# Scores computed in both orientations and a column-tiled attention product, in a two-layer transformer decoder

### What does this kernel compute?

```python
def _L0_xattn_ref(query, key, value, Wq, bq, Wk, bk, Wv, bv, Wo, bo):
    q = query @ Wq.T + bq        # k and v alike, from the context; then split into 16 heads of 8
    ...
    scores = jnp.einsum('bhqd,bhkd->bhqk', q, k) / jnp.sqrt(jnp.float32(dk))
    attn = jax.nn.softmax(scores, axis=-1)
    out = jnp.einsum('bhqk,bhkd->bhqd', attn, v)
    out = out.transpose(0, 2, 1, 3).reshape(B, S, D)
    return out @ Wo.T + bo
...
x = x + _L0_xattn_ref(_layernorm(x, axis=-1), ctx_1024, ctx_1024, ...)
x = x + _L0_ffn_ref(_layernorm(x, axis=-1), ...)
x = x + _L1_attn_ref(_layernorm(x, axis=-1), ...)
x = x + _L1_xattn_ref(_layernorm(x, axis=-1), ctx_1024, ctx_1024, mask_BxSxS2_ik1, ...)
```

### What was edited?

The scores of a tile are computed twice. One iteration computes them with queries on the partitions, and VectorE takes the maxima from them. These are transposed on TensorE and copied by ScalarE; in the next iteration the scores are computed again with keys on the partitions, and eight further matmuls with a constant selector (-1) subtract the maxima in PSUM. One group of matmuls, a visit, holds the first scores of tile t+3 and the second scores of tile t+2. ScalarE exponentiates the second scores straight from PSUM, and the probabilities need no transpose.

The product with the values takes 32 columns of a zero-padded value tile as weights and writes 32 partitions of its output, with 64 probability columns streaming; eight matmuls against blocks of ones give the denominators, already spread over 128 columns. VectorE takes a reciprocal of 128x128 and multiplies once, and the output needs no transpose. The value projection becomes eight column-tiled matmuls. The product and the denominators are issued at the start of the TensorE iteration, ahead of the visit. The layer norm's scaling moves from ScalarE to VectorE, the mask is expanded to 128x256, and rows, rings and banks are renumbered to fit.

```diff
+    for b in range(2):
+        for g in range(NPQ):
+            c[p % QUARTER == NPQ * b + g, C_SEL + P * b + S * g:C_SEL + P * b + S * g + S] = -1.0
+    for g in range(NPQ):
+        for h2 in range(2):
+            first = C_OZ + QROWS * h2 + 2 * HD * g + HD * h2
+            c[S * g:S * g + S, first:first + HD] = 1.0
...
+        vz = [sb(f"vz{i}", [P, 8, VCOLS]) for i in range(RING)]
+        pt = [sb(f"pt{i}", [P, 4, 2, 2, S]) for i in range(2)]
+        mx = sb("mx", [P, 4, QUARTER])
+        rden = sb("rden", [P, P])
+        ot = [sb(f"ot{i}", [P, P]) for i in range(2)]
...
-                    def subtract(hf):
-                        dve.wait_ge(s["max_done"], 2 * t + 7 + hf)
-                        wait(dve, s["pt_done"], 2 * t + 3 + hf)
-                        nc.vector.tensor_tensor(
-                            pr[(r + 3) % 2][:, 512 * hf:512 * hf + 512].rearrange("p (j c x) -> p j c x", j=2, x=S), scores_of(hf),
-                            mx[:, 8 * hf:8 * hf + 8].rearrange("p (j c) -> p j c", j=2).unsqueeze(3).broadcast_to([P, 2, 4, S]),
-                            ALU.subtract).then_inc(s["sub_done"], 1)
...
+                    if live(t + 3):
+                        dve.wait_ge(s["visit_done"], visits(t, seg, span))
+                        wait(dve, s["mt_done"], t + 3)
+                        largest(0)
+                        if live(t + 2):
+                            dve.wait_ge(s["exp_done"], 2 * t + 5)
+                        largest(1)
...
+                    if live(t + 1):
+                        dve.wait_ge(s["av_done"], t + 2)
+                        nc.vector.reciprocal(rden[:, :], ps_o[:, P:2 * P]).then_inc(s["rden"], 1)
...
+                    if live(t + 1):
+                        dve.wait_ge(s["rden"], t + 2)
+                        wait(dve, s["y_done"], t)
+                        nc.vector.tensor_tensor(ot[(r + 1) % 2][:, :], ps_o[:, 0:P], rden[:, :], ALU.mult).then_inc(s["norm_done"], 1)
...
+                        nc.scalar.activation(pt[r % 2][:, 2 * hf:2 * hf + 2, :, :, :].rearrange("p j b h q -> p j (b h q)"),
+                                             ps_s[:, 2 * hf:2 * hf + 2, 256:512], ACT.Exp).then_inc(s["exp_done"], 1)
...
+                    if live(t + 2):
+                        act.wait_ge(s["visit_done"], visits(t, seg, span))
+                        wait(act, s["av_done"], t + 1)
+                        exponentials(1)
+                        if live(t + 3):
+                            act.wait_ge(s["max_done"], 2 * t + 7)
+                        exponentials(0)
...
+                    if live(t + 3):
+                        act.wait_ge(s["mt_done"], t + 4)
+                        lo, hi = min(lo, MT), RT
...
+                        nc.scalar.activation(xcts[r % 2][:, lo:hi], ps_m[:, lo:hi], ACT.Copy).then_inc(s["xct_sb"], 1)
...
+                    if live(t + 1):
+                        pe.wait_ge(s["exp_done"], 2 * t + 4)
+                        pe.wait_ge(s["v_sb"], 2 * t + 4)
+                        wait(pe, s["norm_done"], t + 1)
+                        p_in, v_in = pt[(r + 1) % 2], vz[(r + 1) % RING]
+                        for b in range(2):
+                            for h2 in range(2):
+                                for j in range(4):
+                                    nc.tensor.matmul(ps_o[QUARTER * j:QUARTER * j + QUARTER, S * b:S * b + S],
+                                                     v_in[:, 4 * b + j, QROWS * h2:QROWS * h2 + QROWS], p_in[:, j, b, h2, :],
+                                                     start=h2 == 0, stop=h2 == 1)
+                        for h2 in range(2):
+                            for j in range(4):
+                                last = nc.tensor.matmul(
+                                    ps_o[QUARTER * j:QUARTER * j + QUARTER, P:2 * P].rearrange("p (b q) -> p b q", b=2),
+                                    k.const[:, C_OZ + QROWS * h2:C_OZ + QROWS * h2 + QROWS], p_in[:, j, :, h2, :],
+                                    start=h2 == 0, stop=h2 == 1)
+                        last.then_inc(s["av_done"], 1)
+                    new, old = live(t + 3), live(t + 2)
+                    if new:
                         pe.wait_ge(s["km_done"], t + 4)
                         pe.wait_ge(s["q_sb"], 2 * t + 8)
+                        wait(pe, s["max_done"], 2 * t + 6)
+                    if old:
+                        pe.wait_ge(s["xct_sb"], copies(t - 1, seg, span))
+                    if new or old:
+                        wait(pe, s["exp_done"], 2 * t + 4)
+                    new_mask = new and at(t + 3, seg).mask_in is not None
+                    old_mask = old and at(t + 2, seg).mask_in is not None
+                    if new_mask:
+                        pe.wait_ge(s["mb"], n + 4)
+                        score_mask(True, True)
+                    if old_mask:
+                        score_mask(not new_mask, False)
+                    if new:
                         for b in range(2):
                             for j in range(4):
                                 rows = slice(QUARTER * j, QUARTER * j + QUARTER)
                                 last = nc.tensor.matmul(
+                                    ps_s[:, j, P * b:P * b + P], qm[(r + 3) % RING][rows, b, :, :].rearrange("p h c -> p (h c)"),
+                                    km[(r + 3) % RING][rows, b, :, :].rearrange("p g c -> p (g c)"),
+                                    start=b == 0 and not new_mask and not old_mask, stop=b == 1 and not old)
+                    if old:
+                        for b in range(2):
+                            for j in range(4):
+                                rows = slice(QUARTER * j, QUARTER * j + QUARTER)
+                                nc.tensor.matmul(
+                                    ps_s[:, j, 256 + P * b:256 + P * b + P],
+                                    km[(r + 2) % RING][rows, b, :, :].rearrange("p g c -> p (g c)"),
+                                    qm[(r + 2) % RING][rows, b, :, :].rearrange("p h c -> p (h c)"),
+                                    start=b == 0 and not new and not old_mask, stop=False)
+                        for b in range(2):
+                            for j in range(4):
+                                rows = slice(QUARTER * j, QUARTER * j + QUARTER)
+                                last = nc.tensor.matmul(
+                                    ps_s[:, j, 256 + P * b:256 + P * b + P], k.const[rows, C_SEL + P * b:C_SEL + P * b + P],
+                                    xcts[(r + 1) % 2][rows, MT:MT + P], start=False, stop=b == 1)
+                    if new or old:
+                        last.then_inc(s["visit_done"], 1)
...
+                        for b in range(2):
+                            for c in range(4):
+                                rows = slice(QUARTER * c, QUARTER * c + QUARTER)
+                                first = kv + S * b + QUARTER * (c % 2)
+                                nc.tensor.matmul(
+                                    ps_j[rows, 2 * P + S * b:2 * P + S * b + S].rearrange("p (j d) -> p j d", j=4),
+                                    xct[:, first:first + QUARTER],
+                                    w[:, 2, :].rearrange("p (j g d) -> p j g d", j=4, g=NPQ)[:, :, c // 2, :], start=True, stop=True)
...
+                    if live(t + 3):
+                        pe.wait_ge(s["max_done"], 2 * t + 8)
+                        nc.tensor.transpose(ps_m[:, MT:MT + P], mx[:, :, :].rearrange("p j c -> p (j c)"), ident
+                                            ).then_inc(s["mt_done"], 1)
```

More of the change, by code:

```diff
@@ L24 @@
 RING = 4
-VW = 2 * HD + 1
-VPAD = 96 - 2 * VW
+LEAD = 7
+QROWS = NPQ * 2 * HD
+VCOLS = 2 * (QROWS + HD)
 F = 512
@@ L695, in tile_of, with later, copies, visits @@
             return t - nt * (min(max(t // nt, 0), len(segs) - 1) if seg is None else seg)
+        def later(seg, span):
+            return int(span[0] > 0 if seg is None else seg > 0)
+        def copies(t, seg, span):
+            return t + LEAD + 3 * later(seg, span)
+        def visits(t, seg, span):
+            return t + 4 + later(seg, span)
         def routed(t, seg):
@@ L713, in loop @@
                         body(turn * GROUP + (first + u), (first + u) % GROUP, None, seg, None)
[L714 to L718, removed]
+                some(first + GROUP * turns, end, (0, nt) if seg == 0 else (nt, total))
+            some(-LEAD, 1, (0, nt))
+            loop(1, nt - LEAD, 0)
+            for i in range(LEAD):
+                some(nt - LEAD + i, nt - LEAD + 1 + i, (0, nt))
                 middle(i - 7, (i - 7) % RING)
-            for t in range(-1, 1):
-                middle(t, t % RING)
+            middle(0, 0)
             turns = (nt - 8) // RING
@@ L725, in run @@
                     middle(turn * RING + (1 + u), (1 + u) % RING)
-            for t in range(1 + RING * turns, nt - 6):
```

(155 more changed lines are left out.)

210 lines of the change are left out of this document (70 added, 140 removed).

### What does the profiler show before the change?

How to read it: one execution, slowest core, us unless ns; L and a number is a source line. 1 busy time by engine, 2 the same in 40 slices (tenths; PEclk the granted TensorE clock), 3 DMA queues, 4 the chain that set the end, 5 groups by cost and what they waited for, 6 DMA issues and landing times.

```text
span 1710.4 us, 52144 instructions
## 1 busy us (share of the span) xinstructions
PE 1570.4 (92%) x13851; PEld 1321.3 (77%) x13852; DVE 1309.9 (77%) x4216; ACT 1318.0 (77%) x3583; POOL 831.0 (49%) x2450
## 2 busy tenths in 40 slices
PE   6997599999998999998999999999999999399997
PEld 4775488888885444447888888888888888299997
DVE  5887588888886788876888888889999999344443
ACT  6996599999996787778989989999999998223332
POOL 3552344444442434334444444456888787534443
PEclk9999599999999999998999999999999999699999
DMA  7990000000000000000000000011111111278775
GB/s 200 405 398 21 12 14 13 13 12 12 14 13 1 1 0 0 0 0 2 2 0 0 0 0 0 13 27 26 38 36 39 38 37 33 72 200 232 230 228 150
DMA packets 85216, 108.28 MB, mean 63 GB/s; under 512 B 33682, under 2 KB 62501, under 8 KB 85102
## 3 DMA queue, kind: packets, MB, share of 16 engines
q1 hardware_dynamic: 80494, 98.01, 18.8%
q0 software_dynamic: 4320, 8.53, 1.4%
q10 hardware_dynamic: 288, 0.34, 0.1%
HBM read 63.18 MB, written 44.12 MB: 63 GB/s over the span
## 4 chain that ended last, share of the span: by engine, by line
PE 42%; ACT 21%; issue 12%; DVE 7%; POOL 4%; ACTq 1%; DMA 1%; DVEq 0%; SPq 0%; POOLq 0%
PE sx_ps_pt L1082 7%; ACT sx_pr L996 7%; PE sx_ps_o L1180 6%; PE sx_ps_s L1494 4%; PE sx_ps_s L1498 4%; ACT sx_qm L1036 3%; PE sx_ps_j L1155 3%; ACT sx_xn L1059 3%; ACT sx_vb L1041 3%; PE sx_ps_m L1121 3%; PE sx_ps_j L1157 3%; PE sx_ps_j L1156 3%; PE sx_ps_s L1109 2%; PE sx_ps_o L1506 2%; PE sx_ps_pt L1506 2%
## 5 line engine op out<-in xcount | busy, mean ns | idle before, releaser
L1180 PE MATMUL sx_ps_o<-sx_vb,sx_pt 128*128 128x96 f32 (+1 forms) x3072 | 366.0, 273 | 0.0
L1180 PEld LDWEIGHTS sx_ps_o<-sx_vb,sx_pt 128*128 128x128 f32 x3072 | 360.5, 193 | 0.0
L803 DVE TENSOR_REDUCE sx_mx<-sx_ps_s 128x8 f32<-128x512 f32 x384 | 247.3, 686 | 14.6 <-PE sx_ps_s L1109 8.8
L1001 ACT ACTIVATE sx_pt<-sx_ps_pt 128x512 f32<-128x512 f32 x384 | 229.3, 597 | 30.6 <-PE sx_ps_pt L1082 18.4
L809 DVE TENSOR_TENSOR sx_pr<-sx_ps_s,sx_mx 128x512 f32<-128x512 f32 x384 | 245.5, 679 | 2.8 <-PE sx_ps_pt L1082 2.7
L1082 PE MATMUL sx_ps_pt<-const_sb,sx_pr 128*128 128x128 f32 x1536 | 242.7, 281 | 2.1 <-ACT sx_pt L1001 2.1
L401 POOL TENSOR_TENSOR sx_ln_ve<-sx_ln_mv,sx_ln_eps 128x1 f32<-128x1 f32 x192 | 35.9, 187 | 394.4 <-DVE sx_ln_mv L394 385.0
L996 ACT ACTIVATE sx_pr<-sx_pr 128x512 f32<-128x512 f32 x384 | 221.0, 622 | 4.8 <-DVE sx_pr L809 0.3
L1082 PEld LDWEIGHTS sx_ps_pt<-const_sb,sx_pr 128*128 128x128 f32 x1536 | 172.0, 142 | 25.5 <-issue 2.8
L837 DVE TENSOR_TENSOR sx_on<-sx_ps_o,sx_ri 64x64 f32<-64x64 f32 x768 | 170.7, 222 | 20.2 <-DVE sx_ln_st L825 1.6
L1354 PE MATMUL sx_ps_s<-w1t,ffn_xdt 128*128 128x512 f32 x384 | 175.2, 592 | 0.0
(11 more groups left out here) (248 smaller groups left out, 3729.3 us busy)
## 6 DMA issues: line engine op xcount, KB each, us to landing
exp_w1b<-in_L_ffn_w_dram SPq DMA_DIRECT2D x71, 512.0 KB, 3.9
x_sorted<-no_row SPq DMA_DIRECT2D x1, 34320.0 KB, 95.8
sx_cn<-in_ctx_dram SPq DMA_DIRECT2D x128, 64.0 KB, 1.8
exp_xg<-x_sorted SPq DMA_DIRECT2D x71, 66.0 KB, 2.6
sx_mi<-in_mask_BxSxS_ik_dram SPq DMA_DIRECT2D x128, 32.0 KB
out_dram<-exp_y,exp_token POOLq DMA_INDIRECT x71
x_sorted<-x_sb,place POOLq DMA_INDIRECT x64, 2.6
x_sb<-in_x_dram SPq DMA_DIRECT2D x1, 512.0 KB, 5.0
```

Source lines behind the costliest of these rows:

```text
L803: nc.vector.tensor_reduce(mx[:, 8 * hf:8 * hf + 8].rearrange("p (j c) -> p j c", j=2), scores_of(hf), axis=AX.X, op=ALU.max).then_inc(s["m ...
L1001: nc.scalar.activation(pt[:, 512 * hf:512 * hf + 512], ps_pt[:, :], ACT.Copy).then_inc(s["pt_sb"], 1)
L1180: last = nc.tensor.matmul(ps_o[:, 2 * VW * i:2 * VW * i + width], pt[:, P * i:P * i + P], vb[(r + 1) % RING][:, 2 * VW * i:2 * VW * i + wi ...
```

### How long did it take before?

| | |
|---|---|
| median of 3 runs | 1712.95 us (1710.88 to 1714.29) |
| span of the profiled execution | 1710.4 us |
| TensorE matmul busy | 1570.4 us (92%) |
| TensorE weight load busy | 1321.3 us (77%) |
| VectorE busy | 1309.9 us (77%) |
| ScalarE busy | 1318.0 us (77%) |
| GpSimd busy | 831.0 us (49%) |
| chain that ended last | PE 42%, ACT 21%, issue 12%, DVE 7%, POOL 4% |

### What did the forecast say?

A new loop through VectorE's normalisation was to bound the kernel: 2.0 + 1.29 + 0.95 + 0.29 + 0.28 + 0.15 + 1.6 = 6.55 us. Charging 1.1 us over 192 iterations adds about 215 us, giving 1930 us, range 1770 to 2050.

### What happened to the run time?

Slower: a run takes 8.7% more time than it did.

The changed kernel takes 1861.76 us as a median of 4 runs (1860.69 to 1863.93), against 1712.16 us before: a ratio of 1.0871, 95% interval 1.0855 to 1.0886. It is 149.6 us slower. The profiled execution took 1863.93 us, its span is 1862.1 us.

The account below looks back on a forecast made before the run.

Parts of the forecast that it names:

- The reciprocal: On VectorE, the reciprocal grows from 16 to 128 elements, at 6 ns an element, to about 0.95 us.
- Maxima: On VectorE, both maxima of a visit come before the normalisation and take 1.29 us of the loop.
- statistics: The statistics add 0.29 us to the loop.
- multiplication: The multiplication that normalises the tile on VectorE adds 0.28 us to the loop.
- 0.15 us of handovers: Handovers within the loop of product, visit and normalisation add 0.15 us.
- forecast loop: The next tile's product waits for normalisation, which VectorE does only after both maxima; one round takes 6.55 us.
- TensorE's share: TensorE's part of the loop: a visit of about 2.0 us, and product with denominators at 1.6 us.
- The visit of 24 matmuls: On TensorE, 24 matmuls at 0.73 us for eight take about 2.0 us, since the ends overlap.
- product and denominators: On TensorE, 16 column-tiled product matmuls and eight for the denominators, at 0.04 us a pass, take 1.5 to 1.9 us.
- the charge of 1.1 us: Average added time per iteration over all segments; 192 iterations give about 215 us.
- first segment's iterations were longer: The other two segments start from longer iterations than the middle one's 5.03 us, so the average charge is 1.1 us.
- strongest way to the other side: Tiles stream fully in parallel and the wide reciprocal costs 0.3 us: loop 4.6 us, kernel 1640 us; faster had chance 0.15.

### Why was the prediction right, and where its sum was not?

**Direction and cause.** The prediction said slower, since VectorE would normalise a tile only behind the maxima of the next visit (the group of score matmuls), and the next product with the values waits for that. This is the main cause of the measured 149.6 us: with the reciprocal and the multiplication moved ahead of the maxima, and the layer norm's aggregation behind the residual addition, the kernel took 1707.24 us instead of 1861.76, 154.5 us less, with every matmul of the change kept. A plain iteration (one without a turn of the loop) fell from 5.5 to 4.6 us, and the product's wait for the normalised tile, 128.5 us in all, vanished. This cause makes the kernel slower by itself: with the second cause taken away instead, by loops of four iterations, it still took 1801.84 us, 89.7 us more than before. The second cause, which the prediction did not have, is worth 59.9 us.

**The terms of the loop.** The reciprocal was put at 0.95 us from two narrow operations 50 ns apart at eight elements; it took 0.94. Maxima (1.29 forecast, 1.32 to the reciprocal's start), statistics (0.29, measured 0.23) and multiplication (0.28, measured 0.29) held. The prediction cited no row for its 0.15 us of handovers; the changed kernel's trace has 0.15 us from the end of the multiplication to the next product. The terms of the forecast loop add up to 6.56 us, not the 6.55 written. The Trainium skill, page "VectorE: DVE Perf Modes", section "First, the fixed hardware budget", has the reciprocal run an iterative divide with a repeat count of 8. The trace agrees in so far as 940 ns for 128 elements is over three times the 290 ns of a multiplication of the same shape; that the repeats are the reason, no run here shows.

**The mis-sized terms.** TensorE's share was put too high. The visit of 24 matmuls was forecast at 2.0 us and takes 1.68 from its start to the maxima; product and denominators were forecast at about 1.6 us and take 1.03. The forecast charged each pass of a column tile the 0.04 us of the row-tiled scores; the 32 passes of the product take 0.48 us, 0.015 each. So the loop was forecast at 6.55 us an iteration and takes about 5.5, and the charge of 1.1 us on each of 192 iterations was too large: plain iterations rose by 0.4 us in the first segment (5.1 to 5.5), 0.5 in the second (5.0 to 5.5) and 0.6 in the third (345.4 and 383.8 us over 63 iterations are 5.5 and 6.1). The prediction also held that the first segment's iterations were longer than the second's before; its plain ones hardly were (5.06 against 5.04 us).

**The step that was missing.** The prediction counted matmuls by their time only, not as instructions. The changed loop body of eight iterations has 1,920 matmuls and weight loads, where the one before had about 800 (1,979 matmuls in 200 us of 5.05 us iterations are 50 an iteration, and as many loads). At each turn TensorE waited up to 4 us for instructions, its granted clock fell, and the next iteration ran mostly at the lower level of 1.2 GHz (granted clock 0.56 over 8.9 us). With loops of four iterations, twice the turns and half the body, no iteration was long and the kernel took 1801.84 us, 59.9 us less. The Trainium skill, page "Runtime: NRT & Kernel Launch", section "Instruction fetch mechanics", gives TensorE's instruction memory as 2,048 instructions, refilled in blocks of 256, and says that a taken branch to a target outside the current window of two pages stalls for a fetch. The traces don't contradict the size: bodies of about 800 and 960 lose at most 0.6 us a turn, and the body of 1,920, which has waits besides, stalls; where between them the limit lies, no run shows. They don't bear out a window of two such blocks for TensorE, as 800 and 960 are beyond it and no stall of microseconds is seen.

**Where the expected gain went.** The change did take work off TensorE, and the prediction's strongest way to the other side (tiles fully in parallel, a reciprocal of 0.3 us, a round of 4.6 us) was half right: column tiles do overlap well, but the wide reciprocal costs 0.94 us, and a round of 4.6 us came only where VectorE's order took the normalisation out of the loop. With that order and loops of four iterations the kernel takes 1651.51 us, 60.2 us less than before (ratio 0.9643, interval 0.9625 to 0.9660). The change with these two edits is thus a gain of 60 us, hidden without them under about 155 us of a new wait and 60 us of instruction fetches; the kernel before was not given such edits of its own. That the forecast of 1930 us came within 68 us is partly luck: an oversized loop stood in for the missing fetches.

**What stays open.** The layer norm's aggregation, of 0.17 us, moved together with the normalisation; its share was not tried alone. How long a loop body may be before it stalls lies, as far as the runs show, somewhere between 960 and 1,920 matmuls and weight loads. The masked segment keeps iterations of 5.3 to 5.9 us with both edits; the trace has TensorE busy for 323.0 of 340 us there at a granted clock of 1.00, so mostly TensorE's own work fills them.

### What carries over to other kernels?

When a change moves work between engines, write down for each engine the order of its instructions in one iteration and look for a buffer whose reader stands behind another wait: a reciprocal of 0.94 us and a multiplication of 0.29 us cost 155 us because they were queued behind something that arrived later, and an idle slot of 1.3 us lay just ahead of it. Moving the producer instead of the reader can make it worse: with the product issued at the end of TensorE's iteration and VectorE's order left, the kernel took another 96 us, 87 of them in the masked segment, where TensorE then waited for the mask and the context. Tiling a product finely shortens its time but multiplies its instructions, so count the instructions of the loop body and shorten the unrolling with them.

### What did the runs show of the hardware?

- A loop body of 1,920 matmuls and weight loads on TensorE stalls up to 4.0 us at its turn, one of 960 not; the instruction queue moved 3.62 MB against 1.72 MB. The stall lowers the granted clock (0.56 over the next 8.9 us), so that the iteration at a turn takes 4 to 7 us more than a plain one.
- Column-tiled passes of 64 columns with 32 weight columns follow each other at 0.015 us (32 in 0.48 us), row-tiled passes of 128 columns at about 0.03 us (48 in 1.54 us).
- The reciprocal of 128x128 float32 from PSUM takes 0.94 us, a multiplication of the same shape 0.29.
